# First expert transposed straight from its gathered rows, and the ends of two phases put in another order

## The edit

At the end of token mixing batch 6 goes through `route` like the batches before it; batch 7 gets four PSUM banks for its transposes (`last_bank`), copied in turn by ScalarE and VectorE, and a router product of 128 x 4 columns without a transpose back. VectorE waits later for GpSimd's constants in the routing.

The first expert's four row tiles get a buffer each: `rows0`, `rows1`, a new one, and the space of the first weights `raw[0]` (with the sums in `w_sum`), so the fourth gather waits until the first weights are split, and the load of the third weights waits until all blocks are transposed. VectorE makes the sums of tiles 0 and 2, GpSimd those of 1 and 3, and TensorE transposes from these buffers; nothing of the first expert is stored and read back. For later experts GpSimd's sums wait for step 4 of the pair. The last pair loads h ahead of the spill and the staging and GpSimd makes a first part of `t_sums` before `h_sums`; the first pair of later experts has its `combine` ahead of the next weights; the lists of later experts are multiplied after step 3 in place of step 1.

```diff
         @block.scalar   (token mixing)
+            def copy_last(i):
+                act.wait_ge(zt_ready, CC * (B - 1) + i + 1)
+                at_least(act, lg_done, TT * (B - 1) + i // 2 - 1)
+                nc.scalar.copy(z_t[:, i // 2 % 2, 0:4].rearrange("p c n -> p (c n)"),
+                               last_bank(i)).then_inc(zt_copied, 1)
             reciprocal(B - 1, CC - 1)
+            copy_z_t(B - 2, 0)
+            copy_z_t(B - 2, 1)
             factor(B - 1, CC - 1)
-            for i in range(4):
+            for i in range(2, CC):
                 copy_z_t(B - 2, i)
             seed(OUT, B - 1)
-            for t in range(TT):
-                copy_z_t(B - 2, 4 + t)
-                normalise(B - 1, t)
-            for i in range(CC):
-                copy_z_t(B - 1, i)
-                if i == 1:
-                    copy_wide(0)
-            copy_wide(1)
+            normalise(B - 1, 0)
+            normalise(B - 1, 1)
+            copy_last(0)
+            normalise(B - 1, 2)
+            copy_last(2)
+            normalise(B - 1, 3)
+            copy_last(4)
+            copy_last(6)
...
         @block.tensor   (token mixing)
+            def route_last(t):
+                col = E * (TT * (B - 1) + t)
                 for c in range(CC):
-                    last = nc.tensor.matmul(ps_dn[0:E, 0, k, t * P:(t + 1) * P], wg_sb[:, c], z_t[:, t % 2, c],
+                    last = nc.tensor.matmul(ps_lg[:, col:col + E], z_t[:, t % 2, c], wg_sb[:, c],
                                             start=(c == 0), stop=(c == CC - 1))
...
         def load_w1 and pair in @block.sync   (experts)
+                    if e == 0 and p == 0:
+                        sp.wait_ge(x_t_done, BLOCKS)
                     load_w1(e, p + 2)
-                if p:
-                    spill_sums(e, p - 1)
-                if e + 1 < E and p >= 8 and p % 2 == 0:
-                    stage(e + 1, (p - 8) // 2)
                 if p == PAIRS - 1:
...
                     load_h(e, 0)
+                if p:
+                    spill_sums(e, p - 1)
+                if e + 1 < E and p >= 8 and p % 2 == 0:
+                    stage(e + 1, (p - 8) // 2)
...
-            for t in range(HT):
-                stage(0, t)
-            wait_staged(sp, 0, HT - 2)
-            wait_staged(sp, 0, HT - 1)
-            for k in BUILD:
-                for t in range(HT):
-                    load_x(0, k, t)
...
         @block.gpsimd   (experts)
+            def first_gather(t):
+                if t == 3:
+                    pool.wait_ge(w_hi_done, STEPS)
+                    pool.wait_ge(w_lo_done, STEPS)
+                for half in range(2):
+                    s = HT * half + t
+                    nc.gpsimd.indirect_dma_start(
+                        first_rows[t][:, half], None, z_dram,
+                        bass.IndirectOffsetOnAxis(ap=index[:, 0, s:s + 1], axis=0)).then_inc(first_rows_in[t], 16)
...
             def x_sums(e, t):
+                pool.wait_ge(p1_mm, STEPS * pair_of(e - 1, 8 + 2 * t) + 4)
...
             for t in range(HT):
-                gather(0, t)
+                first_gather(t)
+            first_x_sums(1)
+            first_x_sums(3)
...
         @block.vector   (experts)
-                    for k in (0, 1):
-                        for t in range(HT):
-                            split_x(0, k, t)
-                    for k in (2, 3, 4, 6):
+                    first_x_sums(0)
+                    split_x(0, 0, 0)
+                    split_x(0, 0, 1)
+                    first_x_sums(2)
+                    split_x(0, 0, 2)
+                    split_x(0, 0, 3)
+                    for k in (1, 2, 3, 4, 6):
...
         @block.tensor   (experts)
             def transpose_x(e, k, t):
-                pe.wait_ge(x_in[n % 3], 16 * (n // 3 + 1))
+                if e:
+                    m = n - BLOCKS
+                    block = x_ring[:, m % 3]
+                    pe.wait_ge(x_in[m % 3], 16 * (m // 3 + 1))
+                else:
+                    o = X_ORDER[k]
+                    pe.wait_ge(first_rows_in[t], 32)
+                    if o == 2 or o >= 4:
+                        pe.wait_ge(first_sum_done[t], {4: 1, 5: 2, 2: 3, 6: 4}[o])
+                    block = first_rows[t][:, o // 2, HALF * (o % 2):HALF * (o % 2 + 1)] if o < 4 else first_sums[t][:, o - 4]
...
-                    if e == 0 and p and p % 2 == 0 and p // 2 < E and k == 1:
+                    if e == 0 and p and p % 2 == 0 and p // 2 < E and k == 3:
                         lists(p // 2)
```

More of the change, by code:

```diff
@@ L132, in token_mixing @@
         lg_done = sem("lg_done")
-        wide_copied = sem("wide_copied")
-        router_done = sem("router_done")
+        zt_copied_odd = sem("zt_copied_odd")
         logits_out = sem("logits_out")
@@ L141, in z_buffer, with last_bank @@
             return ek[:, (B - 1) % 2] if b == B - 1 else z_sb[:]
-        def wide(k):
-            return x_sb[0:E, B % XB, 0, k * T:(k + 1) * T]
+        def last_bank(i):
+            return ps_dn[:, i // 2 % 2, i % 2]
         block = ctx.enter_context(nc.Block())
@@ L372, in _ @@
                 batch(b)
+            def copy_last(i):
[3 more added lines that the diff above has]
+                               last_bank(i)).then_inc(zt_copied, 1)
             reciprocal(B - 1, CC - 1)
+            copy_z_t(B - 2, 0)
+            copy_z_t(B - 2, 1)
             factor(B - 1, CC - 1)
-            def copy_wide(k):
-                act.wait_ge(lg_done, TT * (B - 1 + k))
-                nc.scalar.copy(wide(k), ps_dn[0:E, 0, k]).then_inc(wide_copied, 1)
-            for i in range(4):
+            for i in range(2, CC):
                 copy_z_t(B - 2, i)
             seed(OUT, B - 1)
-            for t in range(TT):
-                copy_z_t(B - 2, 4 + t)
-                normalise(B - 1, t)
-            for i in range(CC):
-                copy_z_t(B - 1, i)
-                if i == 1:
-                    copy_wide(0)
-            copy_wide(1)
+            normalise(B - 1, 0)
[6 more added lines that the diff above has]
+            copy_last(6)
         @block.vector
@@ L510, in _ @@
             aggregate(OUT, B - 1)
-            dve.wait_ge(router_done, 2)
+            for i in range(1, CC, 2):
+                dve.wait_ge(zt_ready, CC * (B - 1) + i + 1)
+                at_least(dve, lg_done, TT * (B - 1) + i // 2 - 1)
+                nc.vector.tensor_copy(z_t[:, i // 2 % 2, 4:8].rearrange("p c n -> p (c n)"),
+                                      last_bank(i)).then_inc(zt_copied_odd, 1)
+            dve.wait_ge(lg_done, TT * B)
             nc.vector.tensor_tensor(logits[:], ps_lg[:, 0:TT * B * E].rearrange("p (n e) -> p e n", e=E),
@@ L575, in batch @@
                         transpose_chunk(b + 1, 0)
+                    if c % 2 == 1 and b >= 2:
+                        route(b - 2, c // 2)
                     if c == 7 and b and b != B - 1:
@@ L579, in batch @@
                         transpose_z(b - 2, c + 1)
-                        if c % 2 == 0:
-                            route(b - 2, c // 2)
                     if c in (1, 2) and b:
@@ L591, in _, with transpose_last @@
                 batch(b)
-            def route_wide(b, t):
-                k = b - (B - 2)
-                pe.wait_ge(zt_copied, CC * b + 2 * t + 2)
-                for c in range(CC):
-                    last = nc.tensor.matmul(ps_dn[0:E, 0, k, t * P:(t + 1) * P], wg_sb[:, c], z_t[:, t % 2, c],
+            def transpose_last(i):
+                pe.wait_ge(z_ready, TT * (B - 1) + i // 2 + 1)
+                if i == 0:
+                    pe.wait_ge(dn_ready, CC * B)
+                if i >= 4:
+                    if i % 2 == 0:
+                        pe.wait_ge(zt_copied, CC * (B - 1) + (i - 4) // 2 + 1)
+                    else:
+                        pe.wait_ge(zt_copied_odd, (i - 4) // 2 + 1)
+                for c in range(4):
+                    last = nc.tensor.transpose(last_bank(i)[:, c * P:(c + 1) * P],
+                                               z_buffer(B - 1)[:, i // 2, (4 * (i % 2) + c) * P:(4 * (i % 2) + c + 1) * P],
+                                               ident[:])
+                last.then_inc(zt_ready, 1)
@@ L599, in route_wide @@
+            def route_last(t):
+                col = E * (TT * (B - 1) + t)
+                for c in range(CC):
+                    if c == 0:
+                        pe.wait_ge(zt_copied, CC * (B - 1) + t + 1)
+                    if c == 4:
+                        pe.wait_ge(zt_copied_odd, t + 1)
+                    last = nc.tensor.matmul(ps_lg[:, col:col + E], z_t[:, t % 2, c], wg_sb[:, c],
                                             start=(c == 0), stop=(c == CC - 1))
                 last.then_inc(lg_done, 1)
[L602 to L609, removed]
@@ L611, in _ @@
             transpose_z(B - 2, 0)
             transpose_z(B - 2, 1)
[L613 to L625, removed]
@@ L626, in _ @@
```

(145 more changed lines are left out.)

## What the kernel has to compute

```python
x = x + wkv(time_decay, time_first, layernorm(x), ctx)      # (8, 512, 1024): a scan over 512 positions
z = layernorm(x).reshape(4096, 1024)
logits = z @ Wg + bg                                        # 4 experts
probs = softmax(top-2 of logits, the rest -inf)
for i in range(4):                                          # capacity 1024 rows for each expert
    sel_p, sel_idx = top_k(where(assigned_i, probs[:, i], -inf), 1024)
    h = gelu(z[sel_idx] @ W1[i])                            # 1024 x 1024 x 4096
    out = out.at[sel_idx].add((h @ W2[i]) * sel_p)          # 1024 x 4096 x 1024
return x + out
```

## The kernel as it stood

| what | us |
|---|---|
| median of 3 runs | 3183.66 (3180.36 to 3187.37) |
| profiled execution, time and span | 3177.13, 3175.4 |
| PE busy | 2798.3 (88%) |
| DVE, ACT, POOL busy | 2282.5, 1362.1, 1391.8 |
| a GpSimd sum of 128x512 (`hs<-hp`), mean | 1.302 |
| PE busy in the 20 us from 540, from 560, from 580, from 600 and from 620 | 0.00, 8.27, 15.15, 13.75, 20.00 |
| PE busy in the 660 us from 1200 and in the 660 from 1860 | 645.11, 643.43 |

### Profiler output for the unedited kernel

One profiled execution on the slowest core, in us unless ns is written; L12 is line 12 of the kernel. 1 busy time (PEld: TensorE's weight loads), 2 busy tenths in 40 slices (PEclk: granted clock), 3 DMA queues, 4 the chain that ended last, 5 costly groups with the idle time before them and its releaser, 6 DMA issues. The chain is left out here.

```text
span 3175.4 us, 35737 instructions
## 1 busy us (share of the span) xinstructions
PE 2798.3 (88%) x12884; PEld 2328.9 (73%) x12884; DVE 2282.5 (72%) x2553; ACT 1362.1 (43%) x1945; POOL 1391.8 (44%) x944
## 2 busy tenths in 40 slices
PE   3566660699999999999999999999999999999998
PEld 2565650577778888887788888877888888878886
DVE  7988747477758776777587776676777766657775
ACT  4776640333335433433354334433544344435332
POOL 5877731023555333345462343354633423326333
PEclk9766685899999999999999999999999999999999
DMA  4444233535664546446655464466555544455445
GB/s 159 159 159 159 107 122 113 191 129 176 218 237 156 172 162 164 158 166 218 233 172 179 163 165 147 171 218 222 185 170 173 156 145 156 154 176 174 150 149 113
DMA packets 259068, 531.36 MB, mean 167 GB/s; under 512 B 17104, under 2 KB 82640, under 8 KB 258896
## 3 DMA queue, kind: packets, MB, share of 16 engines
q1 hardware_dynamic: 244928, 495.00, 44.9%
q0 software_dynamic: 13968, 34.08, 5.0%
HBM read 331.90 MB, written 197.13 MB: 167 GB/s over the span
## 5 line engine op out<-in xcount | busy, mean ns | idle before, releaser
L1740 PE MATMUL bank<-x_hi,w_hi 128*128 128x512 f32 x1792 | 705.3, 394 | 40.1 <-DVE hp L1367 38.6
L1740 PE MATMUL bank<-v_hi,h_hi 128*128 128x512 f32 x1792 | 702.0, 392 | 8.6 <-DVE v_lo L1367 8.6
L1741 PE MATMUL bank<-x_lo,w_hi 128*128 128x512 f32 x1792 | 702.3, 392 | 0.0
L1742 PE MATMUL bank<-x_hi,w_lo 128*128 128x512 f32 x1792 | 701.8, 392 | 0.0
L1742 PE MATMUL bank<-v_hi,h_lo 128*128 128x512 f32 x1792 | 698.4, 390 | 0.0
L1741 PE MATMUL bank<-v_lo,h_hi 128*128 128x512 f32 x1792 | 698.1, 390 | 0.0
L1367 DVE TENSOR_TENSOR h_lo<-h_lo,h_hi 128x1024 fp32r<-128x1024 f32 x224 | 330.6, 1476 | 217.4 <-ACT h_hi L1193 217.4
L1112 POOL TENSOR_TENSOR hs<-hp 128x512 f32<-128x512 f32 x64 | 83.4, 1302 | 830.6 <-ACT hp L1214 830.6
L1193 ACT CAST h_hi<-h_lo 128x1024 fp32r<-128x1024 f32 x224 | 235.6, 1052 | 488.9 <-DMA h_lo<-h_rows 483.1
L1740 PEld LDWEIGHTS bank<-x_hi,w_hi 128*128 128x128 f32 x1792 | 339.4, 189 | 118.0 <-issue 46.5
L1740 PEld LDWEIGHTS bank<-v_hi,h_hi 128*128 128x128 f32 x1792 | 336.9, 188 | 80.3 <-ACT h_hi L1193 10.2
(11 more groups left out here) (169 smaller groups left out, 4063.9 us busy)
## 6 DMA issues: line engine op xcount, KB each, us to landing
h_lo<-h_rows SPq DMA_DIRECT2D x224, 512.0 KB, 4.1
raw<-in_L_ffn_W_dram SPq DMA_DIRECT2D x64, 1024.0 KB, 5.5
h_rows<-hs SPq DMA_DIRECT2D x64, 1024.0 KB, 4.4
b<-in_L_ffn_W_dram SPq DMA_DIRECT2D x128, 512.0 KB, 5.9
h_rows<-hp SPq DMA_DIRECT2D x64, 768.0 KB, 3.4
x_ring<-x_rows SPq DMA_DIRECT2D x112, 256.0 KB, 5.0
x_sb<-in_x_dram SPq DMA_DIRECT2D x32, 512.0 KB, 5.3
v_sb<-in_ctx_dram SPq DMA_DIRECT2D x32, 512.0 KB, 9.4
```

The costliest lines, as they stand in the source:

```text
L1740: nc.tensor.matmul(out, lh, rh, start=first, stop=False, skip_group_check=True)
L1741: nc.tensor.matmul(out, lh, rl, start=False, stop=False, skip_group_check=True)
L1742: return nc.tensor.matmul(out, ll, rh, start=False, stop=stop, skip_group_check=True)
```

## Timing with the edit

Run time went down by 3.3%.

The changed kernel takes 3078.36 us (median of 4 runs, 3074.36 to 3085.86), the kernel before in the same comparison 3185.51 (3180.36 to 3189.56): a ratio of 0.9667, with a 95% interval of 0.9641 to 0.9694. The profiled execution took 3074.36 us, its span is 3072.6.

A forecast was written before the change was run, and what follows sets the result against it. PE was taken as nearly always busy from about 580 us, so gains lie where it has nothing to do. 31 + 9 + 10 + 1 + 6 = 57 us saved gives 3127 us, range 3107 to 3149.

The forecast's parts named there:

- 31 up to the first expert's first product: First gather to first product: without store and read back, the product starts at about 549 instead of 579.77, 31 us saved.
- 9 in its steps: First expert's seven steps, every 6.5 us before: work needs about 4.7 us each, so five steps save about 9 us.
- 10 at the end of token mixing: End of token mixing: logits earlier, but the store of z ends the phase near 460, so only about 10 us saved.
- 1 in the routing: Routing: VectorE's later wait for the constants saves 1 us more.
- 6 in the orders inside the experts: Inside the experts: changed orders act on 38.3 us of waits for the combination in 19 places; 6 us credited.
- the first sentence of the forecast: Whole kernel: PE nearly always busy from about 580 us, so gains lie at token mixing's end, before the first product, in expert 1.
- the two terms: First expert: 31 us saved from first gather to first product, and about 9 us in its seven steps.
- the logits "near 455": End of token mixing: four banks and two copying engines bring the logits from 470.57 to near 455.
- The other half of that step: End of token mixing: store of z, at 453.38, may start 2 us earlier, needs 8 to 9 us, ends the phase near 460.
- the way to lose 60 us: Later experts: GpSimd's held row sums delay h sums and next combination by 5.2 us each, over 60 us; slower given 0.02.

## Afterwards

### Why the prediction was right on the direction and wrong on the size

The forecast was 57 us, from 31 up to the first expert's first product, 9 in its steps, 10 at the end of token mixing, 1 in the routing and 6 in the orders inside the experts. Measured were 107 us (3078.36 us, ratio 0.9667, 0.9641 to 0.9694). What was missing are 35 us in the batches of token mixing, which had no term, and some 22 to 31 us in the orders inside the experts, less the 10 us of the end of token mixing, which did not come.

- **Main cause: two parts of like size, of which the sum held one.** The three lines in the batches of token mixing that issue the router product one chunk later, which the account of the change leaves out, had no term at all. With them alone in the kernel before it took 3149.56 us against 3184.94, 35.4 less (ratio 0.9891, 0.9851 to 0.9931). TensorE had waited for ScalarE's copy of z there 24 times, 86.5 us in all; with the next chunk's transposes behind that wait, VectorE's scan started late too. Batches of about 53 us became 46. The failed step is the first sentence of the forecast, that the change pays only where TensorE has nothing to do from the end of token mixing on: the batches were put at nothing, without a reason. The Trainium skill, "PSUM — Partial Sum Buffer", section "Engine vs sequencer instructions", says that TensorE's matmuls start and complete in program order; the trace agrees, since the next chunk's transposes, which did not need the copy, ran only after the product that waited up to 5.1 us for it.
- **The first expert's rows kept on chip: right in mechanism, and close in size.** From the first gather to the first product 21.0 us pass in place of 51.2, 30.2 saved where 31 was said. From there to the start of the seventh step's products it takes 32.0 us in place of 41.0 (514.09 to 546.05 us, before 579.77 to 620.77), 9.0 saved where 9 was said, though not evenly: the first step takes 6.1 us in place of 8.1, the next three come every 4.5 us where 4.7 was said (before every 6.5 to 7.1), and the one after them keeps its 8 us, with a new wait of 3.3 us for a split. With the way through DRAM put back the changed kernel took 3113.01 us, 34.7 more, where the two terms make 40. In the routing 0.8 us went, where 1 was said.
- **The end of token mixing: 10 us forecast, none found.** With the old end put back the changed kernel took 3079.17 us against 3078.36. The failed step is the logits "near 455" by four banks and two copying engines: from the last store of x1 to the logits it takes 30.9 us, before 30.2. The other half of that step missed as well: the last store of z was to start 2 us earlier and, 8 to 9 us long, to end the phase. It starts 18.3 us after that of x1 in place of 13.0, lands 6.6 us later (7.2 before), and the logits come last. From that store on copies no longer bound the end; TensorE did, busy 12.59 of 12.60 us, at a mean granted clock of 0.58, where the old end had 1.00. A router product that takes 1.85 us at the higher clock took 3.41. Scaled to the full clock, TensorE's busy 16.12 us at 0.63 and 12.59 us at 0.58 would be some 11 us shorter, an estimate and as much as was missed. That the clock cost them is read from the trace; no run separates it from ScalarE's new order, by which the last batch's statistics wait 7.6 us behind copies of the batch before. The Trainium skill, "TensorE: Matmul & The Clock Gate", section "What's actually happening", says that the clock goes by how busy TensorE has been; the stop in the experts agrees (1.00 before a stop of 5.0 us, 0.50 after), this end, counted as busy by the profile all the time and at 0.50, the level of 1.2 GHz, in its last 10.5 us, does not, and the measurement decides.
- **The orders inside the experts: credited with 6 us, worth 28 to 37 net.** 37 is what is left of the 107 after 35.4 and 34.7; by the stages of the two traces it is 28: the hidden parts are 57.6 us shorter, 9.0 of them in the first expert's first steps, and the second products 20.3 longer. The failed step is this term: of the 38.3 us of waits for the combination, VectorE's merging of the products, all went, and 6.2 us of waits for the lists beside them. The wait that holds GpSimd's row sums until the fourth step was feared as the way to lose 60 us; without it the changed kernel takes 3096.30 us, so it saves 17.9. Beside those sums VectorE's subtraction of 0.69 us takes 1.77. The Trainium skill, "SBUF — State Buffer", section "SBUF: two separate sides", says that GpSimd and a VectorE operation with two inputs in SBUF lock the shared port pair against each other for a whole instruction; the trace agrees, and a combination with one input in PSUM kept its 0.69 us beside the same sums.
- **A loss inside the gain that nobody priced.** GpSimd's first part of `t_sums`, sums of the second weights, ahead of the sums of h, the hidden values, costs 29.5 us: with the old order of these two alone put back the kernel takes 3048.87 us. The store of the sums and the loads of h behind it come 8.7 us late, ScalarE waits 9.8 us for a load, TensorE stops once in each second product for 3.8 to 5.3 us, and the clock falls to 0.50, the level of 1.2 GHz, after each.

Not split by a run: the list products (6.2 us of waits in the kernel before), the combinations of later experts' first pair (three waits, 5.6 us) and the other orders of the last pair (four waits for the combination, 15.4 us). The traces show these waits gone; what each is worth in time stays open.

### What to carry to other kernels

On an engine that works in order, look in the waits for an instruction that stands directly behind the one whose result it needs by way of another engine; moved one stage later, it finds the result nearly ready (here 86.5 us of waits became 13.8, and the kernel 35.4 us faster), and everything queued behind it moves too. Read every hunk of a change against the waits of the whole span, not only against the stretch that the change is named after. When two engines or an early start are meant to shorten a tail, ask which engine then bounds it and at which clock, and what the work that is put first pushes back in the queues behind it.

### What the runs showed of the hardware that was not expected

TensorE, counted as busy nearly without a break (10.49 of the last 10.50 us before the logits) in short router products of four columns with their weight loads and transposes, was granted 0.50 of its clock, the level of 1.2 GHz; the old end with its wide products, busy 13.82 of 17.20 us, was granted 1.00, the level of 2.4 GHz. Four stops of 3.8 to 5.3 us in the second products, 19.5 us in all, cost 28.1 us there.
